# FFN bias as bf16 parts through one matmul, and the attention latents stacked on 64 partitions, in a Perceiver layer on eight cores

## What was changed

In the attention, the query latents of two heads groups, and for the keys the latent and its pair-swapped copy, now stand one above the other on 64 partitions. Small weights of 32 x 64 give them in eight products for each of q and k, on different rows and columns of the array; the product with wqk is four products of 64 rows; a score is one product of 64 rows, which adds the cosine and the sine part. The mask products stand right before the scores. In the order of ScalarE's program the bias addition after wqk (qf) comes ahead of the third sum of W1; half of the fourth sum is VectorE's. The load of ca_v stands behind two of the quarters of W1.

In the FFN, b1 (2048 values) was copied to all 128 partitions by a 1 MB load, added by a VectorE operation for two quarters of the hidden layer and by a float32 product with a diagonal matrix for the two others. Now three bf16 parts of b1, times three bf16 parts of the row's rate, are nine rows (of 96) of one bf16 product for each quarter; the parts of b1 are made by VectorE during the cross-attention. GELU reads all four quarters from PSUM. ScalarE takes all the sums of W2. VectorE copies the turned x_q, and ScalarE's rounding of the first part of W2 is cut in two, between the GELUs.

```diff
@@ sync engine
             load(weight_b[:, :], ca_in[1], "ca_in1")
-            load(flat(ca_v), ca_in[2], "ca_in2")
             for n in range(KC):
                 load(raw[0][:, n * F:(n + 1) * F], w1_in[n], f"w1_in{n}")
+                if n == 1:
+                    load(flat(ca_v), ca_in[2], "ca_in2")
@@
-                if n == KC - 1:
-                    load(b1_row[:, :], b1_in.to_broadcast([P, F]), "b1_in")
                 load(raw[1][:, n * F:(n + 1) * F], w2_in[n], f"w2_in{n}")
@@ GpSimd
             nc.gpsimd.memset(v_bd[:, :, :, :, :], 0.0).then_inc(sem("v_zero"), 1)
+            nc.gpsimd.memset(rate_parts[:, :, :], 0.0).then_inc(sem("rate_zero"), 1)
+            nc.gpsimd.memset(b1_rest[:, :], 0.0).then_inc(sem("b1_zero"), 1)
@@
+            nc.gpsimd.tensor_scalar(rate_parts[:, :, 0:1], three, 1.0, 0.0, ALU.mult, ALU.add)
+            nc.gpsimd.tensor_scalar(rate_parts[:, :, 1:2], three, first, None, ALU.subtract)
+            nc.gpsimd.tensor_scalar(rate_parts[:, :, 2:3], three, first, second, ALU.subtract, ALU.subtract)
+            for part in range(1, KC):
+                weight_whole(1, part)
             nc.gpsimd.tensor_tensor(x2[:, :], x2[:, :], b2_row[:, :], ALU.add)
-            for part in range(1, KC):
-                weight_whole(1, part)
@@ TensorE
-            for g in range(GH):
-                nc.tensor.matmul(banks[ATT0 + g][:, 0:KC * T], ident_b[:, :], mask_b[:, :], start=True, stop=False)
@@
-            nc.tensor.matmul(banks[Q_LAT_BANK], block["q2l"], flat(q_t), start=True, stop=True)
-            key_half(1)
-            key_latent(0)
-            key_latent(1)
+            latents(Q_LAT0, "q2l_pair", q_t, lambda a: slice(a, KC, 2))
+            key_part(1)
+            key_part(3)
             pe.wait_ge(sem("q_rope"), 2)
-            nc.tensor.matmul(banks[QF_BANK], block["wqk"], flat(rope_cos), start=True, stop=False)
-            nc.tensor.matmul(banks[QF_BANK], block["wqk_swap"], flat(rope_sin), start=False, stop=True)
+            for i in range(2):
+                for a in range(2):
+                    r = slice(a * T, (a + 1) * T)
+                    mm = nc.tensor.matmul(banks[QF_BANKS[a]][i * T:(i + 1) * T, :], block["wqk_pair"][r, :], flat(q_rope[i])[r, :], start=True, stop=True)
+            latents(K_LAT0, "kv2l_pair", k_t, lambda i: slice(2 * i, 2 * i + 2))
@@
+            def latents(first, pair, src, slots):
+                for half in range(2):
+                    for g in range(GH):
+                        r = slice(g * HD, (g + 1) * HD)
+                        mm = nc.tensor.matmul(banks[first + g][half * T:(half + 1) * T, 0:2 * P], block[pair][r, :], src[r, slots(half), :],
+                                              start=True, stop=True)
+            def att_scores(a):
+                masked(a)
+                for g in range(GH):
+                    for i in range(2):
+                        r = slice(i * T, (i + 1) * T)
+                        for b in range(PAIR):
+                            at = banks[ATT0 + 2 * a + i][b * T:(b + 1) * T, g * T:(g + 1) * T]
+                            mm = nc.tensor.matmul(at, qf[a][r, g, b * T:(b + 1) * T], k_rope[a][r, g, b * T:(b + 1) * T],
+                                                  start=False, stop=(g == GH - 1))
+            att_scores(0)
             values_product(1)
+            att_scores(1)
             values_product(2)
             values_product(3)
-            weight_mean(0)
             turn_att(0)
             turn_att(1)
...
+            weight_mean(0)
@@
-            pe.wait_ge(sem("scale_diag"), 1)
-            bias_over_scale(3)
             (four bf16 transposes of x_q)
-            weight_mean(1)
-            bias_over_scale(2)
-            pe.wait_ge(sem("tern0"), KC)
+            (one bf16 transpose of rate_parts)
             for n in range(KC):
                 for k in range(KC):
-                    mm = nc.tensor.matmul(banks[HID_BANKS[n]], xq_t[:, k, :], w1_t[:, k, n * D:(n + 1) * D],
-                                          start=(n < 2 and k == 0), stop=(k == KC - 1))
+                    nc.tensor.matmul(banks[HID_BANKS[n]], xq_t[:, k, :], w1_t[:, k, r], start=(k == 0), stop=False)
+                nc.tensor.matmul(banks[HID_BANKS[n]], rate_rows[:, :], b1_parts[:, r], start=False, stop=True)
+                if n == 0:
+                    weight_mean(1)
@@ ScalarE
-            weight_abs(0, 2, 2 * F, F)
             act.wait_ge(sem("qf"), 1)
-            nc.scalar.activation(flat(qf_t), banks[QF_BANK], ACT.Identity, bias=given("wqkb"))
+            for a in range(2):
+                nc.scalar.activation(flat_of(qf[a]), banks[QF_BANKS[a]], ACT.Identity, bias=given("wqkb"))
             vt_out(0)
-            weight_abs(0, 3, 3 * F, F)
+            weight_abs(0, 2, 2 * F, F)
+            att_exp(0)
             vt_out(1)
-            att_exp(0)
             vt_out(2)
             att_exp(1)
             vt_out(3)
+            weight_abs(0, 3, 3 * F, F // 2)
@@
-            weight_abs(1, 4, 3 * F, F)
-            copy(flat(xq_t), banks[7].bitcast(BF16)[:, 0:D])
-            nc.scalar.activation(whole[1][:, 0:F], raw[1][:, 0:F], ACT.Copy, scale=w_inv[1])
-            for n in range(2):
-                act.wait_ge(sem("hid_out"), n + 1)
-                nc.scalar.activation(part, part, ACT.Gelu)
-            for n in range(2, KC):
+            weight_abs(1, 4, 2 * F, F)
+            weight_abs(1, 5, 3 * F, F)
+            copy(rate_rows[:, :], banks[4].bitcast(BF16)[0:PARTS * QUAD, 0:P])
+            for n in range(KC):
                 nc.scalar.activation(hidden[:, n * D:(n + 1) * D], banks[HID_BANKS[n]], ACT.Gelu, scale=x_sc)
+                if n < 2:
+                    nc.scalar.activation(whole[1][:, at], raw[1][:, at], ACT.Copy, scale=w_inv[1])   # half of the part each
@@ VectorE
-                marked(rotated(0, bank[:, 0:D // 2], "kvb", k_cos[:, ks, :]))
-                step(rotated(1, bank[:, D // 2:D], "kvb_swap", k_sin[:, ks, :]))
-                vec.tensor_tensor(k_rope[:, ks, :], k_cos[:, ks, :], k_sin[:, ks, :], ALU.add)
+                rotated(1, psum[:, K_LAT0:K_LAT0 + GH, a * P:(a + 1) * P], "kvb_pair", k_rope[a])
@@
+            vec.tensor_reduce(abs_sum[0][:, KC:KC + 1], raw[0][:, 4 * F - F // 2:4 * F], AX_X, ALU.add, apply_absolute_value=True)
...
-            for part in range(2):
+            for part in range(KC - 1):
                 between_ones(0, part)
-            vec.tensor_reduce(abs_sum[1][:, 5:6], raw[1][:, 2 * F:3 * F], AX_X, ALU.add, apply_absolute_value=True)
@@
-            vec.tensor_scalar(scale_diag, ident[:, :], x_rec, w_rate, ALU.mult, ALU.mult)
             step(vec.tensor_scalar(x_whole, x2n[:, :], x_rs, None, ALU.mult))
             vec.tensor_scalar(x_q, x_whole, QB, None, ALU.min)
-            for part in range(2, KC):
-                between_ones(0, part)
+            (x_rec, x_rate, x_sc: one column each)
+            vec.tensor_copy(xq_t.rearrange("p k q -> p (k q)"), banks[7].bitcast(BF16)[:, 0:D])
+            between_ones(0, KC - 1)
...
-            hid_out(0)
-            hid_out(1)
```

More of the change, by code:

```diff
@@ L51 @@
 for _name, _width in (("bq", KC), ("bk", KC), ("cab", 3 * KC), ("l2ob", 1), ("wqkb", 1),
-                      ("q2lb", 1), ("kvb", 1), ("kvb_swap", 1)):
+                      ("q2lb", 1), ("kvb", 1), ("kvb_pair", 1)):
     COLS[_name] = (sum(w for _, w in COLS.values()), _width)
 NCOLS = sum(w for _, w in COLS.values())
-BLOCKS = ("q2l", "kv2l", "kv2l_swap", "wqk", "wqk_swap", "l2o")
+BLOCKS = {}
+for _name, _width in (("kv2l", P), ("l2o", P), ("q2l_pair", 2 * HD), ("kv2l_pair", 2 * HD), ("wqk_pair", 2 * HD)):
+    BLOCKS[_name] = (sum(w for _, w in BLOCKS.values()), _width)
+BLOCK_COLS = sum(w for _, w in BLOCKS.values())
 ROWS = ("bv", "cpb", "b2")
 TURNED_TILES = 5
+PARTS, QUAD = 3, 32
 TAIL_ROWS = 16 * -(-(S % P) // 16)
@@ L137, in flat, with flat_of @@
             return t[:, :, :].rearrange("p k n -> p (k n)")
+        def flat_of(ap):
+            return ap[:, :, :].rearrange("p k n -> p (k n)")
         used = [NCOLS]
@@ L373, in weight_mean @@
                 pe.wait_ge(sem("ones"), 1)
[L374 to L377, removed]
+                pe.wait_ge(sem(f"abs{n}"), KC + 2 * n)
+                if n == 0:
+                    pe.wait_ge(sem("abs0_dve"), 1)
+                nc.tensor.matmul(banks[MEAN_BANKS[n]][:, 0:KC + 1 + n], ones[:, :], abs_sum[n], start=True, stop=True).then_inc(sem("w_sum"), 1)
             def score(c):
@@ L505, in _, with key_part @@
                     mm.then_inc(sem("qt"), 1)
[L507 to L517, removed]
+            def key_part(m):
+                i, a = m // 2, m % 2
+                mm = product(banks[KT_BANKS[a]][:, i * P:(i + 1) * P], lambda k: ca_k[:, k, m * P:(m + 1) * P], lambda k: x1n_t[:, k, :])
+                if i == 1:
+                    mm.then_inc(sem("kt"), 1)
@@ new lines, in latents, with masked @@
```

(47 more changed lines are left out.)

242 lines of the change are left out of this document (125 added, 117 removed).

## The computation

```python
x   = x + xattn(layernorm(x), ctx, ctx)        # x (16, 64, 512), ctx (16, 1601, 512)
x   = x + attn(layernorm(x))                   # 16 heads of 32 features, causal over 64
x   = x + ffn(layernorm(x))                    # 512 -> 2048 -> 512

# attn, per head:
q_lat = rope(q @ q2l.T + q2l_b); k_lat = rope(k @ kv2l.T + kv2l_b); v_lat = v @ kv2l.T + kv2l_b
att   = softmax(causal((q_lat @ wqk.T + wqk_b) @ k_lat.T / sqrt(32)))
y     = (att @ v_lat) @ l2o.T + l2o_b           # then c_proj

# ffn = bitlinear(gelu(bitlinear(x, W1, b1)), W2, b2), with
def bitlinear(x, W, b):
    w_scale = mean(abs(W))                       # ternary weights
    Wq = clip(round(W / w_scale), -1, 1) * w_scale
    x_scale = max(abs(x), axis=-1)               # 8-bit rows
    xq = clip(round(x * 127 / x_scale), -128, 127) * x_scale / 127
    return xq @ Wq.T + b
```

## Baseline

| what | value |
|---|---|
| time, median of 3 runs | 114.54 us (114.39 to 115.2) |
| span of the profiled execution, slowest core (core 3) | 113.5 us |
| spans of the eight cores | 110.3 to 113.5 us |
| PE busy / DVE / ACT / POOL | 88% / 45% / 39% / 20% |
| mean granted clock, cores 0, 3 and 4 | 0.985 |
| mean granted clock, other cores | 1.000 |

### One profiled run, no edit

The page is one execution under the profiler, slowest core; times in us unless marked ns, Lnnn a source line. Parts: engine busy times, 40 slices in busy tenths (PEclk is TensorE's granted clock), DMA queues, the critical chain, the costliest instruction groups (busy, mean ns, idle before and its releaser), DMA issues.

```text
span 113.5 us, 2129 instructions; the slowest of 8 cores (110.3 to 113.5 us)
## 1 busy us (share of the span) xinstructions
PE 100.5 (88%) x725; PEld 70.0 (62%) x725; DVE 50.6 (45%) x128; ACT 44.4 (39%) x79; POOL 22.2 (20%) x22
## 2 busy tenths in 40 slices
PE   3987986799999999999979999599899579999790
PEld 3967981385643433354459985598765479459670
DVE  0320430084423243331630377189462987298932
ACT  1331020073064032010240438897879351593640
POOL 6104000000000000000051000001999060397000
PEclk9999999999999999999999999999999976999999
DMA  2899998999999999999999999999999400000002
GB/s 61 177 265 326 351 318 307 370 340 327 314 342 332 345 343 261 324 405 335 323 323 323 358 369 312 349 332 335 346 300 349 173 9 0 0 0 0 0 6 92
DMA packets 5439, 28.79 MB, mean 254 GB/s; under 512 B 739, under 2 KB 1379, under 8 KB 2998
## 3 DMA queue, kind: packets, MB, share of 16 engines
q1 hardware_dynamic: 5280, 28.65, 76.3%
q10 hardware_dynamic: 150, 0.02, 0.1%
HBM read 28.40 MB, written 0.26 MB: 252 GB/s over the span
## 4 chain that ended last, share of the span: by engine, by line
PE 62%; DMA 13%; DVE 9%; issue 6%; SPq 3%; ACT 2%; POOL 0%; DVEq 0%; ACTq 0%; POOLq 0%
DMA key_area<-in_keys 13%; PE psum L429 10%; PE psum L388 8%; PE psum L336 6%; PE psum L364 6%; PE psum L493 3%; SPq L235 3%; PE psum L594 3%; PE psum L471 3%; PE psum L646 3%; PE psum L401 3%; PE psum L331 2%; PE psum L410 2%; PE psum L604 2%; PE psum L623 2%
## 5 line engine op out<-in xcount | busy, mean ns | idle before, releaser
L364 PE MATMUL psum<-ones 128*128 128x128 f32 x120 | 19.3, 325 | 3.9 <-DVE small L831 2.1
L364 PEld LDWEIGHTS psum<-ones 128*128 128x128 f32 x120 | 18.4, 236 | 6.1 <-issue 5.8
L388 PE MATMUL psum<-key_area,v_t 128*64 128x384 f32 (+2 forms) x64 | 11.8, 505 | 1.9 <-DMA key_area<-in_keys 1.5
L305 POOL TENSOR_SCALAR key_area<-key_area,small 128x2048 int16<-128x2048 f32 x4 | 8.8, 2208 | 19.1 <-DVE small L988 19.1
L299 POOL TENSOR_TENSOR small<-small 128x1 f32<-128x1 f32 x3 | 1.8, 585 | 53.2 <-DVE small L831 53.2
L694 ACT ACTIVATE key_area<-key_area 128x2048 bf16<-128x2048 f32 x4 | 7.6, 1911 | 7.3 <-DMA key_area<-in_w 7.3
L388 PEld LDWEIGHTS psum<-key_area,v_t 128*64 128x64 f32 x64 | 4.4, 136 | 7.7 <-issue 6.9
L694 ACT ACTIVATE val_area<-val_area 128x1024 bf16<-128x1024 f32 (+1 forms) x5 | 6.1, 1225 | 3.6 <-DMA val_area<-in_w 3.3
L841 DVE TENSOR_REDUCE small<-psum 128x1 f32<-128x384 f32 (+2 forms) x4 | 2.3, 575 | 11.2 <-PE psum L388 11.2
L305 POOL TENSOR_SCALAR val_area<-val_area,small 128x2048 int16<-128x2048 f32 x3 | 5.9, 1972 | 4.4 <-DVE small L1041 4.4
L655 ACT ACTIVATE turned<-psum 128x256 f32<-128x256 f32 x6 | 2.0, 382 | 11.6 <-PE psum L331 11.6
(11 more groups left out here) (176 smaller groups left out, 170.7 us busy)
## 6 DMA issues: line engine op xcount, KB each, us to landing
key_area<-in_w SPq DMA_DIRECT2D x4, 1024.0 KB, 27.3
val_area<-in_w SPq DMA_DIRECT2D x4, 1024.0 KB, 33.7
key_area<-in_keys SPq DMA_DIRECT2D x4, 768.0 KB, 19.0
key_area<-in_keys SPq DMA_DIRECT2D x2, 1024.0 KB, 14.1
val_area<-in_vals SPq DMA_DIRECT2D x2, 1024.0 KB, 30.1
val_area<-in_vals SPq DMA_DIRECT2D x1, 1536.0 KB, 31.4
key_area<-in_keys SPq DMA_DIRECT2D x2, 642.0 KB, 23.6
weight_a<-in_wq SPq DMA_DIRECT2D x2, 512.0 KB, 7.5
```

Source lines behind the costliest of these rows:

```text
L305: nc.gpsimd.tensor_scalar(whole[n][:, at], raw[n][:, at], w_inv[n], 0.0, ALU.mult, ALU.add).then_inc(sem(f"whole{n}"), 1)
L364: nc.tensor.matmul(bank[:, 0:P], of[:, :], of[:, :], start=True, stop=True)
L388: mm = nc.tensor.matmul(banks[c % 2][b * T:(b + 1) * T, 0:KEYS[c]], v_t[:, kc, b * T:(b + 1) * T], key(c, kc, b), start=(kc == 0), stop=(k ...
```

## Forecast, written ahead of the run

The path was taken to run through TensorE's cross-attention, GpSimd's rounding of W1, the layer norm and the FFN. Gains of 3.9 and 3.0 less 1.5 gave 5.4 us, less a little for b1: 109.3 us, 8 in 10 within 107.4 to 112.0.

## Measured

The edit cost 4.5% of the run time.

The changed kernel takes 119.53 us, median of 5 runs (118.82 to 119.82, and one of 129.79), against 114.54 us before: ratio 1.0453, 95% interval 1.0398 to 1.0508. Slower by 4.5%, where 109.3 us was forecast. The profiled execution took 119.53 us; its spans are 115.9 to 117.7 us, against 110.3 to 113.5 us before.

A forecast was written before the change was run, and what follows sets the result against it.

The forecast's parts named there:

- Nothing on the path changes up to the attention; at most a few tenths are lost: Before the attention: TensorE's cross-attention products set the chain, VectorE has room for b1; no gain, at most a few tenths lost.
- The scores come about 3 us earlier: In the attention: bias addition ahead of a sum of W1 and concurrent small latent products bring scores (73.26) about 3 us earlier.
- GpSimd starts to round W1 half a microsecond earlier at best: GpSimd's 8.76 us rounding of W1, from 79.03, hangs on W1's last quarter and the sums; half a microsecond earlier at best.
- With VectorE's sum of W2 gone, the reciprocal square root runs right after the rounding of W1: 3.9 us gained: Layer norm: without VectorE's 2.29 us sum, the root at 91.59 follows the rounding of W1, near 87.7; 3.9 us gained.
- From the quantised x to the hidden product 1.0 us remains: with the diagonal matrix 3.0 us gained: Quantised x to first FFN product: 3.4 us falls to about 1.0, the diagonal matrix (some 0.6) goes; 3.0 us gained.
- From the hidden product to the last maximum 6.9 us, 1.5 lost: FFN: ScalarE's four GELUs, 2.0 us rounding and a wait for W2's scale make 5.4 us about 6.9; 1.5 lost.
- The tail behind is unchanged: Behind the last maximum of the hidden layer: no change in time.
- The way to the other side: TensorE at half clock through both FFN products, W1's scale later: some 7 us back, 116 us; slower by over 1%: 0.06.

## Afterwards

### Why the forecast of 109.3 us was wrong

The main cause: the FFN part's order of work puts operations of VectorE that wait for GpSimd, or run beside it, onto the path. With the FFN part alone the kernel was 4.1% slower (ratio 1.0407, interval 1.0361 to 1.0454), nearly the whole change's 4.5%, and the median span of cores with a high granted clock (0.96 or more) was 3.9 us above that of the kernel before on the same chip. With the whole change and only two things moved (the third clip of W1 behind the quantised x and the mean of W2 ahead of the hidden product; below: with both orders mended), that median was 0.3 us below that of the kernel before on its chip; for the change as it stands it had been 4.9 us above, in the first comparison, where the kernel before ran faster (114.54 us). By the metric, the slowest core, no gain is shown even then: 118.95 and 117.35 us against 116.57 and 115.67 us, ratio 1.0175, interval 0.9834 to 1.0515.

- *Nothing on the path changes up to the attention; at most a few tenths are lost.* It was 0.8 us at the median core. VectorE's three operations on b1 took 18.58 to 23.4 us, and the first row maximum, at 22.3 to 22.7 us before, began at 23.44 on the profiled core. But with the attention part alone, without that work, x1 (the sum that ends the cross-attention) came no sooner: at 55.9 us, the median of eight cores in a later run. With both orders mended it came at 55.8 us with the work on b1 and at 55.3 us without. By these two runs that work costs some 0.5 us, with cores at different clocks in both; how much of the 0.8 us it is was not separated.
- *The scores come about 3 us earlier.* Right: from x1 to the first scores are 15.6 us (56.16 to 71.73), against 18.3 us before (54.92 to 73.26). The stacked products run side by side: 16 passes for the key latents in 0.69 us, where four pairs took some 0.45 us each.
- *GpSimd starts to round W1 half a microsecond earlier at best.* It started 1.7 us later, 0.8 us of which had been lost at x1 already. Half of the last sum of W1 had moved to VectorE, which took it up only after its attention work (78.31, 1.20 us), and the copy of the value latents and the chain for the scale queue behind it.
- *With VectorE's sum of W2 gone, the reciprocal square root runs right after the rounding of W1: 3.9 us gained.* This step failed worst: it ran 0.9 us later (92.50 against 91.59). The sum was gone, but the diff puts a third clip of W1 into the same place, and that clip waits for GpSimd's third rounding. The forecast never priced it. It then took 2.38 us instead of the 0.69 us of one that runs alone. With the clip moved away the layer norm started 0.11 us after the projection instead of 3.03 us, and the reciprocal square root did run right behind the rounding of W1, but that rounding itself ended later than forecast. With both orders mended the root came at 89.1 us (median of four cores), 1.9 us earlier than the 91.1 us of the kernel before and not 3.9.
- *From the quantised x to the hidden product 1.0 us remains: with the diagonal matrix 3.0 us gained.* This step failed too: it was 2.9 us on the slowest core, and the median hidden product started 1.5 us later than before, where the quantised x had been only 0.5 us later. First, the 3.4 us that the forecast started from were those of the slowest core. In the kernel before, on it and on one other, the keep-warm products queued ahead of the transposes took 4.54 us at a lower clock and ended only 1.3 us after the quantised x; on the six other cores they took 2.92 us, and the whole stretch 1.7 to 2.0 us, so there was about 1.0 us at most to gain there. Second, the hidden product now waits for a chain of three small GpSimd operations on the parts of the rate (the row's factor for b1, in three bf16 parts). The keep-warm products, after 3.15 us of idling, took 4.54 us here as well, but they were not the limit alone: with more of them put in and the same 24 passes back at 2.92 us, the stretch was still 2.8 to 3.2 us and TensorE waited 2.0 us for the parts. With both orders mended it waited 2.1 to 2.2 us, and the clock in the hidden product behind was 0.62 to 0.69 on three of four cores. With the bias left out the stretch was 1.6 us. The part of the step that held is the diagonal matrix: from the layer norm's start to the quantised x 0.5 us went.
- *From the hidden product to the last maximum 6.9 us, 1.5 lost.* Right: 98.16 to 104.92 is 6.8 us.
- *The tail behind is unchanged.* It grew by 2.8 us (from 7.2 to 10.0 on the profiled cores). The mean of W2 stood behind the first hidden quarter, so GpSimd's 5.9 us rounding began 3.7 us later and met VectorE's rounding of the hidden layer, 2.19 us instead of 0.87. TensorE idled 2.0 us for it, and on six of eight cores the granted clock was 0.73 to 0.77 in the last product, which took 7.2 to 7.3 us from its first clip instead of 5.67. With the mean taken early the two roundings took 0.87 us and the last product 5.67 us again. With keep-warm products added and nothing else, only the clock in the last product came back, about 1.5 us of that stretch.
- *The way to the other side* had two of the right pieces, the later scale of W1 and the clock, and gave 116 us; it got a chance of 0.06. The piece it lacked was VectorE against GpSimd.

Added up over the median cores, the forecast's terms -3.9, -3.0 (of which 0.6 is the diagonal matrix), +1.5 and 0 measured +0.9 at the layer norm, +0.5 up to the hidden product (with the 0.5 us that the diagonal matrix gave back), +1.6 up to the last maximum and +2.2 behind it: 5.3 us lost before rounding, in place of 5.4 gained.

On VectorE beside GpSimd, the Trainium skill's "SBUF — State Buffer", section "Who interferes with whom", says that a VectorE copy, cast or tensor_scalar in a two-port mode and a GpSimd instruction want the same pair of ports, and "Whoever issues first gets the shared pair for the whole instruction". The traces agree: the clip that took 2.38 us from 88.08 ended 0.54 us after GpSimd's fourth rounding (89.92), and the same operation took 0.69 us when GpSimd was idle.

What stays open: how the 0.3 us below the kernel before is to be read, since with both orders mended the measured time has an interval of three per cent on either side; what the remaining wait for the parts of the rate costs in all (about 1.6 us of waiting in the rows, and 1.3 us more where the clock fell in the hidden product); why the clock fell on some cores and not on others after equal idling; and the share of b1's parts in the 0.8 us that the cross-attention lost.

### What to carry to other kernels

When a diff takes one operation away from the place ahead of the critical one, look at what now stands there, and at whose result it waits for: an in-order engine loses the gain to the next instruction in its queue. Give elementwise work of VectorE that has to be fast a place where GpSimd is idle, and start GpSimd's long work as soon as its input is there: 3.7 us of delay, nowhere near the path, cost 1.3 us through the collision and, on six of eight cores, about 1.5 us more through the clock. Before taking a stretch of the slowest core as what can be gained, look at the same stretch on the other cores: here it was 3.4 us on two cores and 1.7 to 2.0 us on six. A chain of small GpSimd operations (0.2 to 0.4 us each, with their waits some 1.3 us) is no cheap substitute for one product on an engine that was waiting anyway.

### What the runs showed of the hardware

- The same VectorE clip (128 x 2048, int16 to bf16) took 0.69 us alone and 2.38 us beside a GpSimd rounding. The harm goes both ways: with the clip moved beside the small GpSimd operations, the one that had taken 0.20 us took 0.64, and the next 0.82 instead of 0.32.
- The granted clock near the layer norm differed between cores that did nearly the same. In the kernel before, on core 1, after 1.57 us of idling, the 24 passes of keep-warm products took 2.92 us at 1.00 (2.4 GHz); so did five other cores, after 0.46 to 1.73 us. On core 3, after 2.07 us, and on core 0, after 1.99 us, they took 4.54 us at a mean granted clock of 0.62 to 0.63. But in the tail of the changed kernel, after 2.0 us of idling on every core, six cores fell and two did not, so the length of the gap alone does not decide it. Cores 1 and 3 of the kernel before:

```profile
90.10 2.92 PE L364 MATMUL psum<-ones 128*128 128x128 f32 x24 [1.57 <-DVE small L831]
...
91.59 4.54 PE L364 MATMUL psum<-ones 128*128 128x128 f32 x24 [2.07 <-DVE small L831]
```

- Products of 32 and 64 rows on different parts of the array ran side by side: 32 passes of 64 x 64 x 64 in 0.69 us, where 32 passes of 128 rows and as many columns took 1.15 us in the same attention (L616). "TensorE: Matmul & The Clock Gate" of the Trainium skill, "Part 3: Packing small matmuls — row/col tiling", describes this; the trace agrees that they overlap.
